# First attention: two matmuls into adjacent columns of one bank become one of two 64-column runs

## The chip, the cores and the metric

The kernel runs on one core of one Trainium2 chip. The metric is the device time of one execution in microseconds (us); the time given is the median of three runs.

## The reference, cut to what matters

The program is two transformer layers over 8 batches of 256 tokens of width 128. The first layer's attention has 16 heads of width 8 and relative positions, clipped at a distance of 64, on the keys and on the values. What the change touches is the last einsum pair here:

```python
rk = embK[idx]; rv = embV[idx]      # idx = clip(key - query, -64, 64) + 64
logits = einsum('bhqd,bhkd->bhqk', q, k) + einsum('bhqd,qkd->bhqk', q, rk)
w = softmax(logits, axis=-1)
out = einsum('bhqk,bhkd->bhqd', w, v) + einsum('bhqk,qkd->bhqd', w, rv)
```

Behind it come a mixture of experts, a causal attention and a feed-forward with 4-bit rounding, none of which the change touches.

## The kernel before, in words

The first attention is the function `attention_rel`. It takes the 8 batches in turn (`every_batch`: batch 0 by itself, a hardware loop over pairs, batch 7 by itself). A batch is cut in 16 units `u`; a unit is two of the 16 blocks of 16 queries (`j` and `j+1`) for one half `s` of the heads. 16 queries times 8 heads give the 128 rows of a tile, and the 256 keys come in two chunks `c` of 128.

Each engine runs the same list of steps `k`, each step working on units that lag behind by a fixed number:

- TensorE (`pe`, lines 486 to 625): at even `k` `scores` writes the scores of two units (L522 and L528); `turn` transposes the probabilities of unit `k-2` into a bank (L538, four transposes); `mix` of unit `k-3` (L561) multiplies them with the values; in between stand the projections of the next batch (L497 to L507, steps 3 to 5), `finish` of the last batch (L574 at step 9, L580 at step 10) and its `route` (L588 at step 14, L593 at step 15).
- ScalarE: exponentials with the row sums (L717), the copy of the transposed probabilities to SBUF (L724, the tile `pT`), the copies behind the projections.
- VectorE: row maxima of the scores (L800), then `diagonal`: from the bank of `mix` it multiplies 192 columns by a mask (L808) and sums them (L813); `finish` (L844 to L850) and `route` (L777 to L879) of the last batch.
- GpSimd: the power for the layer norms (L636), the widened queries (L652), the values for far keys `VF` (L659); in the last batch the scatter of tokens to the experts (L1076).

`mix` is the function that changes. For each of two blocks `j` and two key chunks `c` it goes through four parts of 32 rows. A part is a matmul with 32 weight columns (a quarter of `pT`), so that four parts stand side by side on the array, each on a tile of 128 rows and 32 columns, and write to 32 partitions each of the bank. What is multiplied are 64 columns of values (eight heads of 8) and 32 columns of the relative values, four queries of 8, shifted by the block and the part (`rv_at`). Where all keys of a chunk lie beyond the clip (`far`: the chunk 0 of the blocks from 12 on, the chunk 1 of the blocks below 4), the relative value is one constant, which `VF` holds already, and the second matmul falls away. The values `V`, the far values `VF` and the relative values all lie in one tile, `VT`, at the columns from 0, 512 and 1024.

Every f32 matmul is two passes in the trace, each with a weight load of its own. A unit whose blocks have no far chunk (`u` from 4 to 11) thus has 64 passes in its `mix`, 32 of 64 columns and 32 of 32; a unit at the edge (`u` below 4 or from 12) has 48, of which 16 have 32 columns. There are 64 units of each kind.

In `mix` TensorE waits for `pT` (ScalarE) and for the bank (VectorE's `masked`); at the end it raises `pv_done`, for which VectorE's `diagonal` and ScalarE's next copy into the same half of `pT` wait.

Of the kernel before, what the change touches and what calls it, by code (L numbers as in the profile page):

```python
# [20 lines left out]
P = 128  # L21
B, S = 8, 256
NT = B * S // P
TB = S // P
NH, DH = 16, 8
# [5 lines left out]
QT = QB // NQ  # L31
RT = P // NQ
V_AT, VF_AT, RV_AT = 0, 4 * P, 8 * P
RV_LEN = NJ * QB * DH
VT_LEN = RV_AT + 2 * RV_LEN
# [287 lines left out]
def attention_rel(nc, t, mem, tab, rt, banks):  # L323
# [11 lines left out]
    with ExitStack() as ctx:  # L335
        def sb(name, shape, dt=F32):
            return ctx.enter_context(nc.sbuf_tensor(name, shape, dt))

        def sem(name):
# [3 lines left out]
        W, WrT, EK, VT, v_edge, head_mask, pick = (  # L343
            tab[k] for k in ("W", "WrT", "EK", "VT", "v_edge", "head_mask", "pick"))
# [11 lines left out]
        V = VT[:, V_AT:V_AT + 4 * P].rearrange("p (n c d) -> p n c d", n=2, c=TB)  # L356
        VF = VT[:, VF_AT:VF_AT + 4 * P].rearrange("p (n c d) -> p n c d", n=2, c=TB)
# [6 lines left out]
        pT = sb("pT", [P, 2, 2, 2, P])  # L364
# [12 lines left out]
        S_bank, PT_bank, O_bank = banks[0:4], banks[4], banks[5:7]  # L377
# [7 lines left out]
        rows, sign, size = (tab[k] for k in ("mod_rows", "sign", "size"))  # L385
# [103 lines left out]
        def _(pe):  # L489
# [51 lines left out]
            def mix(b, par, u):  # L541
                s = u % 2
                if isinstance(b, int) and b == 0 and u == 0:
                    pe.wait_ge(rv_in, 2 * 16)
                if u == 0:
                    pe.wait_ge(vf_ready, b + 1)
                pe.wait_ge(pT_ready, b * UNITS + u + 3)
                pe.wait_ge(masked, b * UNITS + u + 1)
                for jj in range(2):
                    j = u - s + jj  # L550
                    order = (1, 0) if j >= 12 else (0, 1)
                    for n, c in enumerate(order):
                        far = (c == 0 and j >= 12) or (c == 1 and j < 4)
                        for part in range(NQ):
                            rows = slice(RT * part, RT * part + RT)
                            rv_at = RV_AT + c * RV_LEN + (NJ - 1 - j) * QB * DH + QT * DH * (NQ - 1 - part)
                            pairs = [(VF if far else V)[:, par, c, 64 * s:64 * s + 64]]
                            if not far:
                                pairs.append(VT[:, rv_at:rv_at + QT * DH])
                            for vals, at in zip(pairs, (0, 64)):  # L560
                                mm = pe.matmul(O_bank[u % 2][rows, jj * P + at:jj * P + at + (QT * DH if at else 64)],  # L561
                                               pT[:, u % 2, jj, c, rows], vals,
                                               start=(n == 0 and at == 0), stop=(n == 1), skip_group_check=True)
                mm.then_inc(pv_done, 1)

            def finish(b, k, last):
# [29 lines left out]
            def batch(b, par, first, last):  # L596
                for k in range(UNITS + (3 if last else 0)):
                    if k < UNITS and k % 2 == 0:
                        scores(b, par, k)
                    if behind(b, k, 2, first):  # L600
                        turn(*behind(b, k, 2, first))
                    if behind(b, k, 3, first):
                        bb, u = behind(b, k, 3, first)
                        mix(bb, par if k >= 3 else 1 - par, u)
                    if not last and k in PROJECT_AT:
                        project(b + 1, PROJECT_AT.index(k))
                    if not first and k in FINISH_AT:
                        finish(b - 1, FINISH_AT.index(k), last)
                    if last and k == RANKS_AT:
                        ranks(pe, rt, 0, A_bank)  # L610
                    if not first and k in ROUTE_AT:
                        route(b - 1, ROUTE_AT.index(k))
# [1410 lines left out]
```

## Time and profile before

| what | value |
|---|---|
| median of three runs | 990.96 us (988.14 to 992.35) |
| the profiled execution | 990.71 us |
| its span, first to last instruction | 988.9 us |
| `mix` (L561), first to last start | 54.5 to 470.0 us |
| TensorE busy in the span | 758.2 us, 77% |
| mean granted clock of TensorE | 0.867 |

The rest of the profiled execution's time, 1.8 us, lies outside of the span. In the trace an instruction has a start and a length; matmuls are pipelined and overlap, so a step's cost is read from its start to the start of the step behind it.

### The profile page before, as it was taken

What the parts mean: (1) busy time and instruction counts of PE and PEld (TensorE: products, weight loads), DVE (VectorE), ACT (ScalarE), POOL (GpSimd) and SP (SyncE); (2) the same over time, 40 slices, a digit from 0 to 9 for tenths busy, and PEclk for the clock granted to TensorE, in tenths of its full rate; (3) what the DMA queues carried; (4) which work ended last, traced back from release to release, by engine and by line L of the source; (5) the groups of instructions that cost most, each with busy time, mean ns of one, the idle gap of its engine ahead of it and who ended that gap; (6) DMA issues with size and microseconds to landing.
All of it is one profiled execution on the core that took longest, in us unless ns stands there. A gap on an engine that the chain in (4) does not pass through costs nothing. (4 is left out here: it accounts for less than half of the span.)

```text
span 988.9 us, 29317 instructions
## 1 busy us (share of the span) xinstructions
PE 758.2 (77%) x11771; PEld 547.3 (55%) x11771; DVE 565.1 (57%) x1347; ACT 430.7 (44%) x1114; POOL 283.8 (29%) x367
## 2 busy tenths in 40 slices
PE   0499989798997989898239999625878798777643
PEld 0278867677786868686127677413444454434332
DVE  3278565656565575686623323315557887797653
ACT  0166536454544546354012323124776675545210
POOL 0211111020111111104630000153678676454420
PEclk9899979889897989798559999856898998989765
DMA  7271101001010101001164423124222211200000
GB/s 222 49 256 12 19 8 18 11 13 14 8 19 7 16 8 19 9 9 30 50 168 90 117 69 107 35 53 110 76 76 75 68 31 54 65 6 7 6 11 5
DMA packets 113565, 50.04 MB, mean 51 GB/s; under 512 B 77380, under 2 KB 107076, under 8 KB 112708
## 3 DMA queue, kind: packets, MB, share of 16 engines
q1 hardware_dynamic: 102764, 38.69, 16.3%
q10 hardware_dynamic: 8624, 5.33, 1.8%
q0 software_dynamic: 2048, 4.20, 1.5%
q8 instruction: 94, 1.54, 0.7%
q14 instruction: 35, 0.29, 0.1%
HBM read 34.52 MB, written 13.66 MB: 49 GB/s over the span
## 5 line engine op out<-in xcount | busy, mean ns | idle before, releaser
L717 ACT ACTIVATE probs<-bank,negmax 128x256 f32<-128x256 f32 x256 | 118.7, 472 | 81.6 <-DVE negmax L800 74.7
L1858 DVE TENSOR_REDUCE L_negmax<-bank 128x2 f32<-128x512 f32 x128 | 87.8, 691 | 69.3 <-PE bank L1468 67.1
L561 PE MATMUL bank<-VT,pT 128*32 128x64 f32 (+1 forms) x7168 | 124.4, 218 | 3.0 <-DVE om L808 2.6
L724 ACT ACTIVATE pT<-bank 128x512 f32<-128x512 f32 x128 | 76.5, 598 | 103.1 <-PE bank L538 103.0
L561 PEld LDWEIGHTS bank<-VT,pT 128*32 128x32 f32 x7168 | 106.3, 114 | 26.7 <-issue 25.4
L800 DVE TENSOR_REDUCE negmax<-bank 128x2 f32<-128x512 f32 x128 | 87.5, 684 | 49.0 <-PE bank L528 48.5
L1651 POOL TENSOR_TENSOR L_pT_masked<-L_pT,causal 128x512 f32<-128x512 f32 x64 | 84.9, 1329 | 52.3 <-ACT L_pT L1770 52.3
L528 PE MATMUL bank<-EK,Qr 128*128 128x128 f32 (+1 forms) x512 | 93.6, 330 | 0.0
L528 PEld LDWEIGHTS bank<-EK,Qr 128*128 128x128 f32 x512 | 77.4, 205 | 23.4 <-issue 23.4
L522 PE MATMUL bank<-keys,Qc 64*128 64x256 f32 x512 | 79.2, 432 | 13.6 <-DMA Qr<-queries_dram 7.7
L538 PE MATMUL bank<-ident,probs 128*128 128x128 f32 x512 | 84.2, 290 | 4.2 <-ACT pT L724 4.2
L1770 ACT ACTIVATE L_pT<-bank 128x512 f32<-128x512 f32 x128 | 75.4, 597 | 18.2 <-PE bank L1493 17.2
L808 DVE TENSOR_TENSOR om<-bank,pick 128x192 f32<-128x192 f32 x128 | 45.3, 354 | 44.6 <-PE bank L561 40.0
L538 PEld LDWEIGHTS bank<-ident,probs 128*128 128x128 f32 x512 | 63.8, 150 | 9.7 <-issue 3.3
L813 DVE TENSOR_REDUCE o<-om 128x16 f32<-128x192 f32 x128 | 64.4, 503 | 4.4
L1468 PE MATMUL bank<-K,Q 96*128 96x256 bf16 x256 | 54.8, 300 | 15.7 <-DVE L_negmax L1858 11.5
L1493 PE MATMUL bank<-Q,K 120*128 120x256 bf16 x256 | 54.4, 297 | 15.6 <-ACT L_pT L1770 14.9
L1272 DVE TENSOR_TENSOR hT<-silu_gate,bank 128x320 f32<-128x320 f32 x64 | 30.5, 486 | 57.2 <-PE bank L1205 46.5
L522 PEld LDWEIGHTS bank<-keys,Qc 64*128 64x128 f32 x512 | 47.7, 201 | 23.5 <-issue 14.3
L636 POOL TENSOR_TENSOR route_rstd<-route_var,half_neg 128x2 f32<-128x2 f32 x16 | 11.2, 698 | 166.6 <-DVEq L860 139.1
L1241 ACT ACTIVATE silu_gate<-bank 128x320 f32<-128x320 f32 x64 | 27.2, 437 | 61.9 <-PE bank L1202 56.3
L717 ACT ACTIVATION_READ_ACCUMULATOR probs<-bank,negmax 128x1 f32 x256 | 51.9, 203 | 0.0
(238 smaller groups left out, 1260.3 us busy)
## 6 DMA issues: line engine op xcount, KB each, us to landing
Q<-qk_parts_dram SPq DMA_DIRECT2D x16, 288.0 KB
K<-qk_parts_dram SPq DMA_DIRECT2D x48, 96.0 KB
G<-mod_rows_dram SPq DMA_DIRECT2D x2, 2048.0 KB, 11.1
W_sb<-in_W12T SPq DMA_DIRECT2D x8, 512.0 KB, 4.5
Qr<-queries_dram SPq DMA_DIRECT2D x240, 4.0 KB
qk_parts_dram<-qk_parts SPq DMA_DIRECT2D x8, 384.0 KB, 2.7
expert_in<-zeros SPq DMA_DIRECT2D x8, 320.0 KB, 14.7
xe<-expert_in SPq DMA_DIRECT2D x8, 320.0 KB, 3.2
```

The source lines that it names most:

```text
L522: pe.matmul(S_bank[(u + s) % 4][:, jj * S:(jj + 1) * S], Qc[rows, j, :, :].rearrange("p q h -> p (q h)"), keys[rows, par, j // 4, :], star ...
L528: mm = pe.matmul(S_bank[(u + s) % 4][:, jj * S + lo:jj * S + hi], Qr[:, par, s, j, :, :].rearrange("p q h -> p (q h)"), EK[:, 240 - QB * j ...
L538: mm = pe.transpose(PT_bank[:, n * P:(n + 1) * P], probs[:, u % 4, jj, c * P:(c + 1) * P], ident[:])
L561: mm = pe.matmul(O_bank[u % 2][rows, jj * P + at:jj * P + at + (QT * DH if at else 64)], pT[:, u % 2, jj, c, rows], vals, start=(n == 0 an ...
L717: a = act.activation(probs[:, u % 4, jj, :], S_bank[u % 4][:, jj * S:(jj + 1) * S], ACT.Exp, bias=negmax[:, u % 4, jj:jj + 1], accum_out=s ...
L724: act.activation(pT[:, u % 2, :, :, :], PT_bank[:].rearrange("p (j c n) -> p j c n", j=2, c=2), ACT.Identity).then_inc(pT_ready, 1)
L800: dve.tensor_reduce(negmax[:, u % 4, :], S_bank[u % 4][:].rearrange("p (j n) -> p j n", j=2), AX.X, ALU.max, negate=True).then_inc(max_don ...
L813: dve.tensor_reduce(o8[:, par, s, j:j + 2, :], om[:, u % 2, :, :].rearrange("p j (g d) -> p j d g", d=DH), AX.X, ALU.add).then_inc(summed, 1)
L1468: mm = pe.matmul(S_bank[i % NS][:, c * S:(c + 1) * S], Q9[0:M_ROW, q % 3, h, c * P:(c + 1) * P], K9[0:M_ROW, q % 3, h, :], start=True, sto ...
L1651: pool.tensor_tensor(pM[:, at:at + 2, :, :], pT[:, at:at + 2, 0:4:3, :], causal[:].unsqueeze(1).broadcast_to([P, 2, 2, P]), ALU.mult).then ...
L1770: act.activation(pT[:, i % RING, :, :].rearrange("p n d -> p (n d)"), T_bank[(n - 1) % 2][:], ACT.Exp).then_inc(t_read, 1)
L1858: dve.tensor_reduce(negmax[:, i // MG % 2, :, i % MG], S_bank[i % NS][:].rearrange("p (c n) -> p c n", c=TB), AX.X, ALU.max, negate=True). ...
```

## The change

For a chunk that is not far, the two matmuls of a part become one. Its moving operand has two runs of 64 columns: the values and, `rv_at - v_at` columns further on in `VT`, the relative values. Its output are 128 adjacent columns of the bank. Of the second run the first 32 columns are those of before; the other 32 are neighbours in the table that land in columns 96 to 127 of the block's part of the bank, which nobody reads. For a far chunk the one matmul of 64 columns stays.

```diff
                             rv_at = RV_AT + c * RV_LEN + (NJ - 1 - j) * QB * DH + QT * DH * (NQ - 1 - part)
-                            pairs = [(VF if far else V)[:, par, c, 64 * s:64 * s + 64]]
-                            if not far:
-                                pairs.append(VT[:, rv_at:rv_at + QT * DH])
-                            for vals, at in zip(pairs, (0, 64)):
-                                mm = pe.matmul(O_bank[u % 2][rows, jj * P + at:jj * P + at + (QT * DH if at else 64)],
-                                               pT[:, u % 2, jj, c, rows], vals,
-                                               start=(n == 0 and at == 0), stop=(n == 1), skip_group_check=True)
+                            out = O_bank[u % 2][rows, jj * P:jj * P + 64 + (0 if far else 64)]
+                            if far:
+                                vals = VF[:, par, c, 64 * s:64 * s + 64]
+                            else:
+                                v_at = V_AT + (par * TB + c) * P + 64 * s
+                                vals = bass.AP(VT, v_at, [[VT_LEN, P], [rv_at - v_at, 2], [1, 64]])
+                                out = out.rearrange("p (k d) -> p k d", k=2)
+                            mm = pe.matmul(out, pT[:, u % 2, jj, c, rows], vals,
+                                           start=(n == 0), stop=(n == 1), skip_group_check=True)
                 mm.then_inc(pv_done, 1)
```

A unit without far chunks then has 32 passes of 128 columns; a unit at the edge has 16 of 128 and 16 of 64.

## Rows read from the trace of the kernel before

**Rows 1.** The page's 40 slices of the span: TensorE busy, granted clock, in tenths.

```profile
PE   0499989798997989898239999625878798777643
...
PEclk9899979889897989798559999856898998989765
```

**Rows 2.** TensorE's waits, 55 to 484 us: us in total, times, longest.

```profile
PE bank L588 <- DVE XN L879: 23.4, 7, 3.5
...
PE bank L538 <- ACT pT L724: 3.3, 7, 1.1
...
PE bank L505 <- ACTq L707: 2.8, 6, 0.5
```

**Rows 3.** L561 by form, 0 to 484 us: busy us, mean ns, idle before.

```profile
L561 PE MATMUL bank<-VT,pT 128*32 128x64 f32 x4096 | 120.5, 233 | 3.0 <-DVE om L808 2.6 <-issue 0.4
L561 PE MATMUL bank<-VT,pT 128*32 128x32 f32 x3072 | 94.5, 198 | 0.0
```

**Rows 4.** TensorE in order of time, batch 3: start us, length us, what.

```profile
233.58 0.60 PE L538 MATMUL bank<-ident,probs 128*128 128x128 f32 x4
234.11 0.99 PE L561 MATMUL bank<-VT,pT 128*32 128x64 f32 x64
235.04 1.13 PE L522 MATMUL bank<-keys,Qc 64*128 64x256 f32 x8
236.10 1.16 PE L528 MATMUL bank<-EK,Qr 128*128 128x128 f32 x8
```

**Rows 5.** TensorE in order of time, end of batch 3 and begin of batch 4.

```profile
248.83 1.31 PE L561 MATMUL bank<-VT,pT 128*32 128x64 f32 x48
250.07 1.02 PE L593 MATMUL bank<-WrT_sb,xnT 128*128 128x8 f32 x4
251.02 2.08 PE L522 MATMUL bank<-keys,Qc 64*128 64x256 f32 x8
253.03 2.08 PE L528 MATMUL bank<-EK,Qr 128*128 128x128 f32 x8
...
256.94 0.87 PE L561 MATMUL bank<-VT,pT 128*32 128x64 f32 x48
257.74 0.49 PE L522 MATMUL bank<-keys,Qc 64*128 64x256 f32 x2
```

**Rows 6.** L561 alone in slices of 0.1 us: TensorE busy, weight loads, granted clock.

```profile
239.55:239.65 0.10, 0.09 (x5) 0.09 (x9) 1.00 0.10 5
...
248.82:248.92 0.10, 0.09 (x4) 0.10 (x8) 0.50 0.00 0
```

**Rows 7.** TensorE in order of time, the projections of batch 3's step 4 and 5.

```profile
214.59 0.59 PE L501 MATMUL bank<-HT,WkT_sb 128*128 128x256 f32 x2
215.02 0.60 PE L538 MATMUL bank<-ident,probs 128*128 128x128 f32 x4
...
217.20 0.39 PE L507 MATMUL bank<-WqdT_sb,HT 128*128 128x128 f32 x2
217.42 0.39 PE L505 MATMUL bank<-WvT_sb,HT 128*128 128x128 f32 x2
```

**Rows 8.** TensorE in order of time, cut at 239.95 us: passes started until then.

```profile
239.56 0.59 PE L561 MATMUL bank<-VT,pT 128*32 128x64 f32 x32
```

**Rows 9.** VectorE in order of time, first and last of 29 lines, batch 3.

```profile
233.86 0.42 DVE L844 TENSOR_TENSOR gated<-bank,bo_b 128x256 f32<-128x256 f32 x1 [2.04 <-PE bank L580]
...
247.43 0.29 DVE L879 COPY XN<-stage 128x256 f32 x1
```

**Rows 10.** VectorE and GpSimd in order of time, end of the first attention.

```profile
482.44 0.17 DVE L783 TENSOR_SCALAR route_var<-route_mv 128x2 f32<-128x2 f32 x1
482.51 0.96 POOL L1076 DMA_INDIRECT expert_in<-XN,route_to  x1 [0.30 <-issue]
483.50 0.73 POOL L636 TENSOR_TENSOR route_rstd<-route_var,half_neg 128x2 f32<-128x2 f32 x1
```

## The prediction

> **What bounds the kernel now.** I read the page's slices first. TensorE is busy nine tenths and more through most of the slices in which the first attention runs, at the full clock but for a dip per batch [rows 1]. Then its waits: between 55 and 484 us the long ones are seven before L588, 23.4 us, one for each batch that is routed; six before L505 and seven before L538 are short [rows 2]. Outside of these places TensorE goes from one group of matmuls to the next, so a longer or shorter `mix` moves the batch one for one; inside them it doesn't.
>
> Next, L561 by form: 4096 passes of 64 columns and 3072 of 32 [rows 3]. The change leaves 1024 of the first form, turns 3072 into 128 columns and drops the 3072 narrow ones. Half of the passes of an ordinary mix go, but its columns rise: a full mix (64 passes, units 4 to 11) has 8 x 64 + 8 x 32 = 768 columns on each of the four tiles and gets 8 x 128 = 1024; an edge mix (48 passes) has 640 and gets 768. The question is whether a mix pays for passes or for columns.
>
> What a mix costs is its start to the next group's start: a full mix 235.04 - 234.11 = 0.93 us [rows 4], an edge mix 257.74 - 256.94 = 0.80 us at the full clock, 2.4 GHz, and 250.07 - 248.83 = 1.24 us at half of it, 1.2 GHz [rows 5]; the clocks stand in the slices of such mixes [rows 6].
>
> **The price of a pass.** Two passes of 256 columns take 215.02 - 214.59 = 0.43 us, two of 128 take 217.42 - 217.20 = 0.22 us [rows 7]. So an f32 pass costs 0.11 us for 128 columns and goes with the columns: 0.055 for 64, 0.028 for 32. The two mixes agree: the full one has 16 narrow passes more, four on each tile, and takes 0.13 us more, 0.03 each [rows 4, 5].
>
> The Trainium skill, "TensorE: Matmul & The Clock Gate", Back-to-back issue gap, gives 1 to 64 columns about the same 60 cycles and 128 columns 134. By that a narrow pass would cost what a 64-column one does, and joining them would be about free. The measured 0.03 against 0.055 us speaks against it, and the sum below goes by the rows.
>
> **A mix, before and after.** The four tiles run side by side, so a mix is the chain of one tile plus what is fixed. Fixed: four transposes of 0.11 us take 234.11 - 233.58 = 0.53 us until the mix begins [rows 4], so 0.09 us pass when the form of the tiles changes; and the four tiles start one behind the other: the first slice, of which the mix has 0.09 us, holds five starts, so 0.02 us or less from tile to tile [rows 6]; I estimate 0.04 us for the last tile. Together 0.13 us.
> - Full, now: 8 x 0.055 + 8 x 0.028 = 0.66, plus 0.13 = 0.79; measured 0.93. So 0.14 us are lost between passes. Edge, now: 8 x 0.055 + 4 x 0.028 = 0.55, plus 0.13 = 0.68; measured 0.80, lost 0.12. Edge at half clock: 2 x 0.55 + 0.13 = 1.23; measured 1.24, nothing lost. The loss thus comes where passes follow each other too quickly. And the first 32 passes of a full mix are all started after 0.39 us, about what their chain needs (0.33 + 0.05); the loss lies in the second half [rows 8].
> - Full, after: 32 passes, each twice as long. I take no loss: 8 x 0.11 + 0.13 = 1.01 us, **0.08 more**. Edge, after: 4 x 0.11 + 4 x 0.055 + 0.13 = 0.79, **no change**. Edge at half clock: 2 x 0.66 + 0.13 = 1.45, 0.21 more.
>
> No row shows a pass of two runs at a distance. Lower bound: as the 128 adjacent columns of L507, 0.11 us. Upper bound: as two passes of 64, which is 0.11 us by columns, plus the loss of today, 0.14 and 0.12 us a mix. I take the lower one, as the mix at half clock, whose passes come as far apart as they will at the full clock after the change, loses nothing. Less than nothing is the third rival below.
>
> The 32 unused columns cost nothing beyond the stream: VectorE reads the same 192 columns. No DMA, no other engine's instruction and no wait is added or moved.
>
> **How many mixes are on the path.** In batches 1 to 7 VectorE waits 2.04 us for L580 and then works through 29 lines up to the copy of XN with no wait for TensorE, 233.86 to 247.72 us [rows 9]; L588 behind that is TensorE's 3 us wait [rows 2]. L580 stands behind mix 7. So mixes 8 to 11 lie beside VectorE, 0.3 us more against a wait of over 3 us: hidden. Mix 2 of six batches lies before the 0.5 us wait at L505: hidden too. At the end the last four mixes feed a layer norm that is ready at 482.61 us, while GpSimd comes free of its scatter at 483.47 [rows 10]: 0.9 us of cover against four times 0.21.
>
> On the path are: full mixes, 8 in batch 0 (no routing there) and 4 in each of seven, **36**; edge mixes 8 in batch 0, seven in each of the next six (units 0, 1, 3 and 12 to 15) and 4 in the last, 54, of which the trace has about **9** at half clock (unit 12 of six batches, unit 13 of three) and **45** at the full one.
>
> Sum: 36 x 0.08 = 2.9 us; 45 x 0 = 0; 9 x 0.21 = 1.9 us, of which I count half, 0.9, as the half-clock stretch ends by itself and what is pushed out of it runs twice as fast (L522: 2.01 against 1.06 us [rows 4, 5]). Together +3.8 us on the profiled 990.71 us, 994.5 us. The profiled execution lies 0.25 us below the median of the runs shown, so the forecast for the median is **994.5 us**, 0.4% above it. The bound for telling a change from none is 0.5%, 5 us: 986.0 to 995.9.
>
> **Rivals.**
> - *The loss stays* (slower). If a pass of two runs opens its second run like a new pass, a mix keeps its 0.14 and 0.12 us: full +0.22, edge +0.11, so 36 x 0.22 + 45 x 0.11 + 1.9 = 14.8 us, 1005.5; with half of the loss, 999.5. For it: the loss is measured at full clock. Against: it is absent in the first 32 passes. It decides from 0.02 us a mix on, as 81 mixes then bring the 1.4 us still missing to 995.9.
> - *The pair is free* (no change). By the skill's page above, a narrow pass costs the same as a wide one: then a full mix now is 16 x 0.055 and after 8 x 0.11, nothing gained or lost, 991 us. The same comes out if another engine sets the pace. Against: the 0.03 us of a narrow pass, and the few waits of TensorE.
> - *The count of passes rules* (faster). 0.80 / 64 = 0.0125 us from start to start: with half of the starts a full mix would take 32 x 0.0125 + 0.20 = 0.60 us, 0.33 less, an edge mix 0.20 less; 36 x 0.33 + 45 x 0.20 = 21 us, 970 us. For it: the second half of a mix. Against: 48 passes at half clock take 1.24 us, so columns rule there.
> - *The dips fall otherwise.* The stretches at half clock differ from batch to batch in these slices [rows 1]; a batch that begins later may catch a longer or shorter one, some 2 us either way over seven batches by the 0.95 us that L522 alone loses in one.
>
> **How the numbers follow.** Forecast 0.55 (of it four fifths within 0.5%, one fifth above, by the dips); the loss stays 0.22; the pair is free 0.15; the passes rule 0.08. Slower by over 0.5%: 0.11 + 0.22 = 0.33. Same: 0.44 + 0.15 = 0.59. Faster: 0.08. The range goes from the free pair less a dip's worth, 990, to half of the loss and a dip, 1001; it leaves out the passes' case and the whole loss. The forecast's own range is 992 to 997.
>
> **What would show it.** Right: L561 with 3072 passes of 128 columns and 1024 of 64; a full mix of 1.01 us, an edge mix of 0.80, 1.45 at half clock; TensorE's wait before L588 shorter by some 0.2 us a batch; L580 of batch 7 later by about 4 us. Wrong: a full mix below 0.93 (passes rule) or over 1.1 us (the loss stays); an unchanged batch with longer mixes (another engine set the pace).

## The result, and the profile after

The changed kernel takes 988.26 us (median of 20 runs, 983.82 to 993.43), the kernel before 990.97 us in as many: a ratio of 0.9971, 95% interval 0.9957 to 0.9984, so 2.7 us or 0.3% **faster**. The forecast was 994.5 us with a range from 990 to 1001; the change came out on the other side of zero, 1.7 us below the range. All ratios here leave out runs more than 1.5% above the fastest of their kernel, which concerns one kernel alone: two of the twelve runs of "units 4 to 11" below, with which its ratio of means would be 0.9971 and not 0.9951.

The passes are as forecast. L561 is L564 now; by form, from 0 to 484 us (busy us, mean ns, idle before) against [rows 3]:

```profile
L564 PE MATMUL bank<-VT,pT 128*32 128x128 f32 x3072 | 122.6, 283 | 2.0 <-DVE om L810 2.0
...
L564 PE MATMUL bank<-VT,pT 128*32 128x64 f32 x1024 | 40.3, 232 | 0.0
```

And so is the price of a mix. TensorE in order of time in batch 3 (start us, length us), a full mix as in [rows 4]:

```profile
235.68 0.60 PE L538 MATMUL bank<-ident,probs 128*128 128x128 f32 x4
236.21 1.08 PE L564 MATMUL bank<-VT,pT 128*32 128x128 f32 x32
237.22 1.13 PE L522 MATMUL bank<-keys,Qc 64*128 64x256 f32 x8
```

From start to start it takes 237.22 - 236.21 = 1.01 us, against 0.93 before and 1.01 forecast. What was not forecast stands at the end of the same batch, which answers to [rows 5]:

```profile
249.87 0.65 PE L590 MATMUL bank<-ident,stage 128*128 128x128 f32 x2 [3.20 <-DVE XN L881]
250.31 1.06 PE L538 MATMUL bank<-ident,probs 128*128 128x128 f32 x4
251.30 1.51 PE L564 MATMUL bank<-VT,pT 128*32 128x128 f32 x32
252.74 0.90 PE L595 MATMUL bank<-WrT_sb,xnT 128*128 128x8 f32 x4
253.57 1.13 PE L522 MATMUL bank<-keys,Qc 64*128 64x256 f32 x8
254.63 1.16 PE L528 MATMUL bank<-EK,Qr 128*128 128x128 f32 x8
...
257.56 0.87 PE L564 MATMUL bank<-VT,pT 128*32 128x128 f32 x32
258.36 0.49 PE L522 MATMUL bank<-keys,Qc 64*128 64x256 f32 x2
```

An edge mix at the full clock takes 0.80 us (257.56 to 258.36), as before. The one behind the wait for L590 takes 252.74 - 251.30 = 1.44 us at half clock, 0.2 more than before and as forecast. But L522 behind it takes 254.63 - 253.57 = 1.06 us and L528 1.00: the full clock is back already. Before, both ran at half clock in this batch, 2.01 and 1.87 us [rows 5].

The granted clock shows it for the whole program, in tenths in the page's slices, against [rows 1]:

```profile
PE   0599989799897989896249999427888898777643
...
PEclk9899979989998999998569999855988998989765
```

and for single batches, the first mix of one to the first mix of the next (its length in us; busy us and instructions of PE, PEld, DVE, ACT and POOL; the granted clock as a share of 2.4 GHz; the DMA's share and GB/s). Before, batches 1 to 6:

```profile
98.64:152.06 53.42, 48.90 (x1116) 40.30 (x1115) 32.80 (x85) 26.96 (x86) 7.92 (x10) 0.90 0.11 13
152.06:209.09 57.03, 49.52 (x1116) 40.81 (x1115) 32.69 (x85) 27.14 (x86) 7.92 (x10) 0.88 0.11 13
209.09:261.71 52.62, 48.12 (x1115) 39.69 (x1114) 33.05 (x85) 26.92 (x86) 7.92 (x10) 0.94 0.11 13
261.71:318.36 56.65, 49.48 (x1115) 40.76 (x1114) 32.60 (x85) 27.14 (x86) 7.94 (x10) 0.88 0.11 13
318.36:370.99 52.63, 48.13 (x1115) 39.71 (x1114) 33.09 (x85) 26.93 (x86) 7.91 (x10) 0.94 0.11 13
370.99:424.78 53.79, 49.09 (x1116) 40.50 (x1115) 32.15 (x81) 27.07 (x87) 7.21 (x9) 0.90 0.11 13
```

After:

```profile
99.14:153.35 54.21, 50.08 (x732) 40.15 (x731) 32.55 (x85) 27.11 (x86) 7.92 (x10) 0.91 0.10 12
153.35:210.85 57.50, 50.12 (x731) 40.05 (x730) 32.65 (x85) 27.16 (x86) 7.92 (x10) 0.91 0.10 12
210.85:262.33 51.48, 47.35 (x731) 38.07 (x730) 33.34 (x85) 26.95 (x86) 7.92 (x10) 0.97 0.11 12
262.33:318.38 56.05, 48.91 (x731) 39.09 (x730) 33.39 (x85) 27.12 (x86) 7.93 (x10) 0.94 0.10 12
318.38:368.31 49.93, 45.80 (x732) 36.82 (x731) 33.39 (x85) 26.97 (x86) 7.93 (x10) 1.00 0.11 13
368.31:419.77 51.46, 47.12 (x732) 37.82 (x731) 32.15 (x81) 27.04 (x87) 7.21 (x9) 0.97 0.11 13
```

The two batches at whose end the hardware loop turns around are some 4 us longer in both. Where the clock stays about as it was (the first), the batch is 0.8 us longer; where it rises, the batch is shorter, by 2.7 us in the fifth, which has no dip at all. The scatter behind the attention (L1078) starts 4.7 us earlier, 453.3 against 458.0 us. Of that 3 us are gone again at the end of the span, 987.2 against 988.9, by longer half-clock stretches in the second attention, which the change doesn't touch (between 700 and 800 us the granted clock is 0.88, against 0.93 before). So single profiles are not enough here; the mean clock of all runs is better: it is 0.875 with the change and 0.867 before (the mean over the 30 runs of before that the first four experiments share). As the clock has two levels, a share of 0.0075 more means 2 x 0.0075 x 988 = 15 us less at half clock.

TensorE's waits from 55 to 484 us, against [rows 2]:

```profile
PE bank L590 <- DVE XN L881: 22.7, 7, 3.4
...
PE bank L505 <- ACTq L709: 3.2, 7, 0.5
...
PE bank L538 <- ACT pT L726: 2.1, 7, 0.9
```

The seven waits before L590 are 0.1 us shorter each, where 0.2 was forecast; the mix ahead of them is 0.08 us longer, and another 1.2 us is gone from the waits before L538. The L580 in the steps of batch 7 (L582 now), forecast to come 4 us later, comes earlier: at 441.61 us, against 446.29.

### The profile page after: what moved, and what is told of

Read it like the earlier page. It is cut to its first block and busy times, and to the rows that moved or that the text cites. A ratio compares the mean times of both kernels' runs of the same rounds, so it can differ in the third digit from the quotient of the medians.

```text
span 987.2 us, 23173 instructions
## 1 busy us (share of the span) xinstructions
PE 763.6 (77%) x8699; PEld 539.5 (55%) x8699; DVE 566.3 (57%) x1347; ACT 431.6 (44%) x1114; POOL 283.9 (29%) x367
## 5 line engine op out<-in xcount | busy, mean ns | idle before, releaser
L564 PE MATMUL bank<-VT,pT 128*32 128x128 f32 (+1 forms) x4096 | 130.4, 271 | 2.0 <-DVE om L810 2.0
L564 PEld LDWEIGHTS bank<-VT,pT 128*32 128x32 f32 x4096 | 102.0, 114 | 25.6 <-issue 23.7
L528 PE MATMUL bank<-EK,Qr 128*128 128x128 f32 (+1 forms) x512 | 90.7, 322 | 0.0
L528 PEld LDWEIGHTS bank<-EK,Qr 128*128 128x128 f32 x512 | 74.9, 199 | 22.8 <-issue 22.8
L522 PE MATMUL bank<-keys,Qc 64*128 64x256 f32 x512 | 77.3, 423 | 12.8 <-DMA Qr<-queries_dram 6.5
L538 PE MATMUL bank<-ident,probs 128*128 128x128 f32 x512 | 82.9, 287 | 2.9 <-ACT pT L726 2.9
L1470 PE MATMUL bank<-K,Q 96*128 96x256 bf16 x256 | 57.3, 313 | 15.7 <-DVE L_negmax L1860 11.3
L538 PEld LDWEIGHTS bank<-ident,probs 128*128 128x128 f32 x512 | 62.8, 148 | 11.1 <-issue 6.2
L522 PEld LDWEIGHTS bank<-keys,Qc 64*128 64x128 f32 x512 | 46.7, 196 | 26.3 <-issue 17.9
```

The costliest lines, as they stand in the source:

```text
L522: pe.matmul(S_bank[(u + s) % 4][:, jj * S:(jj + 1) * S], Qc[rows, j, :, :].rearrange("p q h -> p (q h)"), keys[rows, par, j // 4, :], star ...
L528: mm = pe.matmul(S_bank[(u + s) % 4][:, jj * S + lo:jj * S + hi], Qr[:, par, s, j, :, :].rearrange("p q h -> p (q h)"), EK[:, 240 - QB * j ...
L538: mm = pe.transpose(PT_bank[:, n * P:(n + 1) * P], probs[:, u % 4, jj, c * P:(c + 1) * P], ident[:])
L564: mm = pe.matmul(out, pT[:, u % 2, jj, c, rows], vals, start=(n == 0), stop=(n == 1), skip_group_check=True)
L1470: mm = pe.matmul(S_bank[i % NS][:, c * S:(c + 1) * S], Q9[0:M_ROW, q % 3, h, c * P:(c + 1) * P], K9[0:M_ROW, q % 3, h, :], start=True, sto ...
```

## The experiments

Two theories were on the table after the result. **Theory 1**: the joined edge mix behind the wait, at half clock, is what shortens the half-clock stretches. **Theory 2**: the joined full mixes do it, by a longer batch or a shorter wait ahead of L588. A third possibility was that the stretches are beside the point and the joined form saves time in itself.

**Which units are joined.** Nine kernels keep both forms and choose by the unit; the conditions differ, the rest of the diff is the same:

```diff
-                            pairs = [(VF if far else V)[:, par, c, 64 * s:64 * s + 64]]
+                            if u == 12:
+                                out = O_bank[u % 2][rows, jj * P:jj * P + 64 + (0 if far else 64)]
...
+                            else:
+                                pairs = [(VF if far else V)[:, par, c, 64 * s:64 * s + 64]]
```

Units 0 to 3 and 12 to 15 (`not 4 <= u < 12`):

> Joined matmuls in the edge mixes alone (units 0 to 3 and 12 to 15), full mixes as before. Theory 1 (the joined edge mix behind the wait at L588 goes with shorter stretches at half clock): full mixes 0.93 us, edge mixes 0.80 us, half-clock stretches of the routed batches as short as with the whole change (about 40 us in all between 135 and 470 us, against 68 before), so 2.9 us better than the whole change: about 985.4 us, ratio to before 0.994 to 0.995. Theory 2 (the longer full mixes shift the batch and shorten the wait, and that shortens the stretches): stretches as before, 68 us, time 991 us.

Units 4 to 11 (`4 <= u < 12`):

> Joined matmuls in the full mixes alone (units 4 to 11). Theory 1: the price of the full mixes with nothing for it, 36 x 0.08 = +2.9 us, half-clock stretches as before (about 68 us): 994 us. Theory 2: the stretches shorten as with the whole change (about 40 us): 988 us. Both: full mixes 1.01 us.

Unit 12 alone:

> Joined matmuls in unit 12 alone, the first mix behind the wait at L588. Theory 1 in its narrow form: most of the shortening of the half-clock stretches is there, 986 to 988 us. If the later edge mixes matter too: between that and 991. Theory 2: 991 us, stretches about 68 us.

Unit 11 alone, units 4 to 10, units 11 and 12, and unit 1 as a control:

> Joined matmuls in unit 11 alone, the last mix ahead of the wait for L588. It is 0.08 us longer, and as VectorE's chain sets the end of the wait, TensorE's idle time there falls from 3.32 to 3.20 us, at no price on the path. Theory 2a (the shorter idle time ahead of L588 is what makes the full-only kernel faster: some batches then have no stretch at half clock): mean clock 0.873 to 0.877, time 986 to 988.5 us. Theory 2b (it takes the other full mixes too): 991 us, mean clock 0.867.

> Joined matmuls in units 4 to 10, not in 11: idle time ahead of L588 3.32 us as before, price on the path 35 x 0.08 = 2.8 us. Theory 2a: 993 to 995 us, mean clock 0.867. Theory 2b: 987 to 989 us, mean clock 0.874.

> Joined matmuls in units 11 and 12, the mixes ahead of the wait and behind it, with nothing to pay on the path. Theory 1 and 2a together: at least as good as either alone, 984 to 987 us, better than the changed kernel. Otherwise 988 and more.

> Control: joined matmuls in unit 1 alone, an edge mix that is neither ahead of the wait nor behind it; 16 passes less a batch as in the kernel with unit 12 alone. Theory 1: 991 us, mean clock 0.867. If any batch with fewer instructions is faster: 987 to 989 us, as with unit 12.

Measured, each against the kernel before on the same chip (whose mean clock was 0.865 to 0.867):

| joined in | median us | ratio to before | 95% interval | mean clock |
|---|---|---|---|---|
| all (the change) | 988.26 | 0.9971 | 0.9957 to 0.9984 | 0.875 |
| edge units | 986.42 | 0.9958 | 0.9937 to 0.9979 | 0.875 |
| unit 12 | 987.88 | 0.9964 | 0.9941 to 0.9986 | 0.877 |
| units 11 and 12 | 986.90 | 0.9942 | 0.9920 to 0.9963 | 0.877 |
| unit 1 | 995.70 | 1.0031 | 1.0013 to 1.0048 | 0.866 |
| unit 11 | 991.23 | 0.9987 | 0.9969 to 1.0006 | 0.868 |
| units 4 to 10 | 993.15 | 1.0010 | 0.9986 to 1.0034 | 0.867 |
| units 4 to 11 | 987.29 | 0.9951 | 0.9921 to 0.9982 | 0.875 |

Unit 12 alone gives all that the eight edge units together give, within the intervals, and unit 1, which joins as many passes, gives nothing (it is 3 us slower, which no theory expected). Where it loses them its trace shows: TensorE at the end of batch 2, where the loop turns around,

```profile
194.40 1.02 PE L604 MATMUL bank<-WrT_sb,xnT 128*128 128x8 f32 x4
198.02 1.64 PE L522 MATMUL bank<-keys,Qc 64*128 64x256 f32 x5 [2.60 <-ACT probs L728]
200.96 1.22 PE L522 MATMUL bank<-keys,Qc 64*128 64x256 f32 x3 [1.30 <-issue]
202.11 2.07 PE L528 MATMUL bank<-EK,Qr 128*128 128x128 f32 x8
```

From the start of L604 to that of L528 it takes 7.72 us here and 7.42 at the other loop end, against 6.04 and 5.73 before (L593 to L528): 3.4 us in all, as a second stop comes within L522. The kernel with unit 12 alone has the same stop (7.59 us at both ends in its trace) and is faster all the same. It is the mix behind the wait, then, as theory 1 has it. TensorE in the kernel with unit 12 alone, batch 3:

```profile
249.61 0.69 PE L599 MATMUL bank<-ident,stage 128*128 128x128 f32 x2 [3.10 <-DVE XN L890]
...
251.08 1.48 PE L565 MATMUL bank<-VT,pT 128*32 128x128 f32 x32
252.49 0.61 PE L604 MATMUL bank<-WrT_sb,xnT 128*128 128x8 f32 x4
253.03 1.14 PE L522 MATMUL bank<-keys,Qc 64*128 64x256 f32 x8
```

As in the changed kernel, L522 behind the mix has the full clock again. This isn't so in every batch, and the traces show when. The 15 traces without the six matmuls that are taken up below have six waits ahead of L588 each that another batch follows, 90 in all; in six of the traces mix 12 is the longer one (the change, the edge units, unit 12, units 11 and 12, and two kernels with a wide pair that come next). By where the stretch at half clock begins, seen from the first matmul behind the wait, it lasts (of several stretches, the first):

| it begins | mix 12 as before | longer mix 12 |
|---|---|---|
| from 0.62 us ahead to 0.13 us behind | 23 waits, 6.8 us once, else 10.2 or 13.7 | 19 waits, 3.4 us in each |
| earlier | 20 waits, 10.2 or 13.7 us | 14 waits, 10.2 us, once 13.7 |
| later | 7 waits, 6.8 to 13.7 us | none |
| no stretch | 4 waits | 3 waits |

So it isn't the position alone that makes the stretch short: at the same position it is short with the longer mix and never with the shorter one. And where it begins earlier, the longer mix doesn't help.

Theory 2a is not borne out by unit 11: its wait fell to 3.20 us as expected, and the time stayed, 0.9987 with 1 within the interval. Theory 2b is not borne out by units 4 to 10 (a ratio of 1.0010, where it expected 987 to 989 us). But the full mixes together were faster against every expectation of theory 1; that is taken up below.

**The columns or the passes.** In the next kernel the two matmuls stay two, and the second is 64 columns wide as the joined one's second run; first in all units, later in unit 12 alone:

```diff
-                                pairs.append(VT[:, rv_at:rv_at + QT * DH])
+                                pairs.append(VT[:, rv_at:rv_at + 2 * QT * DH])
...
-                                mm = pe.matmul(O_bank[u % 2][rows, jj * P + at:jj * P + at + (QT * DH if at else 64)],
+                                mm = pe.matmul(O_bank[u % 2][rows, jj * P + at:jj * P + at + 64],
```

> Still two matmuls for a part, but the second is 64 columns wide like the joined one's second run, 32 of them unread: passes of before, columns of after. If a mix pays for its columns and the change saves the loss between passes: a full mix of 16 x 0.055 + 0.13 = 1.01 us without a loss, up to 1.15 with the loss of 0.14; an edge mix 0.79 to 0.91. If a pass had a floor of 64 columns: 0.93 and 0.80 as before. For the time: with stretches as before 36 x 0.08 to 0.22 and 45 x 0 to 0.11, 994 to 1004 us; with stretches as after 5 us less.

999.88 us, a ratio of 1.0070 (1.0037 to 1.0103), at a mean clock of 0.876. TensorE with a full and an edge mix of this kernel:

```profile
79.92 1.17 PE L561 MATMUL bank<-VT,pT 128*32 128x64 f32 x64
81.02 1.14 PE L522 MATMUL bank<-keys,Qc 64*128 64x256 f32 x8
...
95.80 0.97 PE L561 MATMUL bank<-VT,pT 128*32 128x64 f32 x48
96.70 1.13 PE L522 MATMUL bank<-keys,Qc 64*128 64x256 f32 x8
```

A full mix takes 1.10 us, an edge mix 0.90: of the loss of 0.14 and 0.12 us some 0.09 and 0.11 stays as long as the passes are as many, and it is gone when they are joined. So the step of the prediction by which joining saves the loss is shown, and with it that here a pass of 32 columns costs less than one of 64: widening it cost 0.17 us in a full mix.

> Unit 12 alone: still two matmuls a part, the second 64 columns wide, so the 48 passes of before with the columns of the joined form; at half clock the mix takes 1.44 us, as joined. If the gain of unit 12 comes with the longer, wider mix behind the wait: 986 to 989 us, mean clock 0.874 to 0.877. If it comes with the fewer passes and weight loads: 991 to 992 us, mean clock 0.867.

987.53 us, 0.9965 (0.9951 to 0.9978), mean clock 0.875. The passes are those of before, the columns those of the change, and the gain is there in full. TensorE in its batch 2:

```profile
192.01 1.06 PE L538 MATMUL bank<-ident,probs 128*128 128x128 f32 x4
193.00 1.53 PE L561 MATMUL bank<-VT,pT 128*32 128x64 f32 x48
194.46 0.65 PE L593 MATMUL bank<-WrT_sb,xnT 128*128 128x8 f32 x4
```

The mix takes 1.46 us at half clock, and L593 behind it, 1.02 us long at half clock [rows 5], is done in 0.65: the clock rises within it. The fewer passes, instructions and weight loads are not what unit 12 gains by: the gain is there as soon as the mix behind the wait is as long as the joined one. How large it is by itself is known only to a few us: the loop ends take 5.56 and 5.53 us in this trace, 2 us less each than with the joined unit 12, and yet this kernel gains no more.

**The price without the dips.** Three kernels put six f32 matmuls into TensorE's wait ahead of L588, into columns of a bank that are free there and that nobody reads; otherwise they are the kernel before, the changed one and the one with joined edge units:

```diff
                 if k == 2:
+                    pe.wait_ge(y_biased, b + 1)
+                    for n in range(6):
+                        pe.matmul(A_bank[:, 0:S], ident[:], EK[:, 0:S], start=True, stop=True)
                     pe.wait_ge(r_ready, b + 1)
```

> The kernel before, with six f32 matmuls of 256 columns that nobody reads (2.6 us) in TensorE's wait in front of L588, so that the stretches at half clock behind it should go. Theory 1+2 (the change moved the time through these stretches): half-clock time between 135 and 470 us from 61 us to under 25; a batch period of about 49.5 us, 52.5 at the two ends of the loop; time 968 to 975 us. If the stretches cost little: 985 us and more.

> The changed kernel with the same six matmuls in the wait. If the joined matmuls have the price that the prediction worked out and the stretches at half clock hid it: 2.9 us slower than the kernel before with the same matmuls (2 to 4 us), about 0.3%. If the joined form saves time in itself: 2 us or more faster than that kernel.

> Joined edge mixes, full mixes as before, and the same six matmuls in the wait. With the stretches gone the edge mixes gain nothing: within 1 us of the kernel before with the six matmuls, and 3 us faster than the changed kernel with them.

Measured: 975.90 us (0.9829, interval 0.9810 to 0.9847), 974.62 us (0.9832, 0.9810 to 0.9855) and 972.72 us (0.9807, 0.9789 to 0.9825). **All three beat both kernels by over 1%.** The first is just above the 968 to 975 us expected of it. Batch 0, batch 1 and batch 3 of each, in the same columns as above; the kernel before with the six matmuls:

```profile
54.70:100.30 45.60, 44.20 (x1106) 36.27 (x1106) 34.99 (x87) 26.63 (x84) 6.53 (x8) 1.00 0.34 93
100.30:150.00 49.70, 47.94 (x1130) 39.54 (x1130) 33.43 (x85) 26.99 (x86) 7.93 (x10) 1.00 0.12 14
206.80:256.40 49.60, 47.89 (x1127) 39.55 (x1126) 33.37 (x85) 26.97 (x86) 7.94 (x10) 1.00 0.12 14
```

the changed kernel with them:

```profile
54.60:98.90 44.30, 43.92 (x719) 35.30 (x718) 34.99 (x87) 26.59 (x84) 6.53 (x8) 1.00 0.35 95
98.90:148.90 50.00, 48.64 (x748) 39.02 (x746) 33.47 (x85) 27.06 (x86) 7.92 (x10) 1.00 0.11 13
203.40:253.40 50.00, 48.65 (x747) 39.05 (x748) 33.44 (x85) 27.03 (x86) 7.93 (x10) 1.00 0.11 13
```

and the one with joined edge units:

```profile
54.20:97.90 43.70, 43.32 (x979) 35.92 (x980) 34.97 (x87) 26.63 (x84) 6.53 (x8) 1.00 0.36 102
97.90:147.50 49.60, 47.85 (x1001) 39.52 (x1001) 33.37 (x85) 26.96 (x86) 7.92 (x10) 1.00 0.12 14
202.00:251.70 49.70, 47.97 (x1004) 39.60 (x1005) 33.47 (x85) 27.05 (x86) 7.92 (x10) 1.00 0.12 13
```

With the clock at 1.00 in all of them, a routed batch is 0.3 to 0.4 us longer with joined full mixes, four times the 0.08 us of the prediction, and the same with joined edge mixes. With the 0.6 us of batch 0 and 0.3 to 0.4 in each of the other seven that makes about 3 us by the rows, for which the prediction had 2.9. In the times the changed kernel's ratio is 0.0025 above the third's, 2.5 us, but with five runs each the two intervals overlap. The expectation that the changed kernel be slower than the first of the three by as much was missed: they are level. So was the one that the third be within 1 us of the first: it is 3.2 us faster. The rows say where: batch 0 is 1.3 us shorter (and 1.9 in the third), and at the two loop ends the time from the last group of `route` to L522 is 3.3 and 3.5 us, against 5.0 and 4.8 in the first. Both are stretches of code met for the first time or jumped to, and the changed kernel has fewer instructions; that loading them is the cause was only argued, not tried, and unit 1 speaks against fewer passes being enough: it has fewer than before and longer loop ends. Without the six matmuls the loop ends are alike, 3.4 and 3.1 us before, 3.5 and 3.3 after.

**A longer batch by itself.** One matmul that nobody reads ahead of L574, 0.32 us a batch:

```diff
                     pe.wait_ge(a_free, 3 * B + 1 if last else 3 * (b + 3) + 1)
+                    pe.matmul(A_bank[:, 0:192], ident[:], EK[:, 0:192], start=True, stop=True)
```

> The kernel before with one f32 matmul of 192 columns that nobody reads in front of L574, once a batch: 0.32 us more on TensorE's path in seven batches, as much as four joined full mixes, with no pass joined. If the longer batch alone moves the half-clock stretches: faster than before, 987 to 989 us, mean clock 0.874. If it takes the joined passes: +2.2 us, 993.5 us, mean clock 0.867.

999.00 us, 1.0064 (1.0049 to 1.0080), mean clock 0.863: slower by 6.4 us, and further than either expectation. The loop ends are 1.2 and 1.3 us longer here (4.6 and 4.4 us); with the 2.2 us of the matmul that makes 4.7 of the 6.4. A longer batch by itself doesn't raise the clock.

**The full mixes once more.** In halves, and the whole again beside them:

> Joined matmuls in units 8 to 11, which lie beside VectorE's chain in the routed batches; price on the path only in batch 0, 0.3 us. If the half of the full mixes that is hidden carries the gain of the full-only kernel: 985 to 988 us. If that kernel's gain is of no part but of the batch's length as a whole, or chance: 991 to 992 us.

> Joined matmuls in units 4 to 7, all on the path: price 32 x 0.08 = 2.6 us. If this half carries the gain of the full-only kernel: 986 to 989 us. Otherwise 993 to 995 us.

> The full-only kernel once more, beside its two halves on the same chip. If its gain is real: ratio 0.993 to 0.998. If it was chance: 1.001 to 1.004, the price of 2.9 us.

Units 8 to 11: 992.07 us, 1.0002 (0.9986 to 1.0017), mean clock 0.867. Units 4 to 7: 992.68 us, 0.9996 (0.9977 to 1.0015), 0.869. All eight: 988.24 us, 0.9970 (0.9944 to 0.9996), 0.874. So the gain came twice, though the times of that kernel spread from 981.5 to 994.3 us and the second interval ends just below 1, and no part has it alone. In the traces it looks otherwise than unit 12's: the stretches there are none shorter than 6.8 us, but some batches have none at all (batch 3 in the first trace of this kernel, batches 3 and 5 in the second, batch 3 with units 4 to 7, batch 5 in the changed kernel). The trace of before and those with unit 11, units 8 to 11, units 4 to 10 or the extra matmul have a dip in each batch. Over all 90 waits, six of the 40 that last 3.06 to 3.22 us have no stretch, and one of the 50 longer ones: the shorter wait may have its part in it, but unit 11, which has it, shows no gain clear of noise.

## Why the prediction was wrong

- **What bounds the kernel, and the price of a mix: right.** 1.01 us for a full mix (forecast 1.01), 0.80 for an edge mix (0.79), 1.44 at half clock (1.45); columns are paid for and passes are not, and joining saves the loss. That mixes 8 to 11 are hidden is borne out by the batch with the clock at 1.00, which is 0.3 to 0.4 us longer and not 8 x 0.08 = 0.6.
- **The sum: the full mixes' term held, the half-clock term had the wrong sign.** 36 x 0.08 = 2.9 us is about 3 by the rows and 2.5 by the times, the latter not clear of noise. For the mixes at half clock the prediction had 9 x 0.21, half of it counted, +0.9 us, "as the half-clock stretch ends by itself". That is the step that failed. The stretch doesn't end by itself at a given time: its end moves with what TensorE does in it, as the table above shows, 3.4 us with the longer mix where it is 6.8 and more with the shorter one. The mix behind the wait is 0.2 us longer, and in return L522 and L528 behind it run at full clock in many batches. Unit 12 alone is worth -3.6 us (0.9964 of 991.4), where the prediction had a cost. A small slip beside it: with the profiled execution 0.25 us below the median, the sum gives 994.8 us for the median and not 994.5.
- The parts don't add up to the whole: the edge units alone bring 4.2 us (0.9958), the full ones 3.0 to 4.9, both together 2.7. From the whole, -2.7 us less the 2.5 to 3 us of the full mixes leaves some -5.5 us for the rest, where +0.9 us had been forecast; unit 12 covers -3.6 of it. What the joined full mixes add by the batches without a dip is shown in its size (their kernel is 3 to 5 us faster in spite of their price) and not settled in its cause: neither the shorter wait of unit 11, nor a longer batch, nor either half of them does it.
- **The rival of the dips** was named, with "some 2 us either way", as chance from batch to batch. It was a systematic effect of the change, seen in the mean of its runs, and nearly twice as large with unit 12 alone.
- The other rivals: the loss doesn't stay, the pair is not free and the count of passes doesn't rule, each by the durations above. The Trainium skill, "TensorE: Matmul & The Clock Gate", Back-to-back issue gap, has about the same 60 cycles for 1 to 64 columns. For these f32 passes that doesn't hold, as the wide pair shows: 0.17 us more for 32 columns more in each of 32 passes, eight to a tile.

## What to carry to other kernels

Before costing an edit on TensorE, look at where its clock dips, and price separately what the edit does to the first work behind each dip: two tenths of a microsecond there outweighed the price of all the longer full mixes. Where the engine waits a few microseconds for a chain of another engine, matmuls that nobody reads, placed in the wait, can keep the clock up: six of them brought 1.7% here, six times what the change did, though each of the two loop ends became 1.6 to 1.8 us longer with them. And where a kernel's time depends on such dips, compare the mean clock of many runs, not the span of one profile.

## What the runs showed of the hardware

- A difference of 0.2 us in the first mix behind a 3.3 us wait goes with the full clock's return a few microseconds earlier: in batch 3 of the changed kernel L590 starts at 249.87 us and L522, at 253.57, runs at 2.4 GHz, 3.7 us on; before, L588 started at 247.78 us and L522 and L528 still ran at 1.2 GHz, until 254.90 us, 7.1 us on. The same was seen with 48 passes in the mix as with 32, though not in every batch of either; in which, the table of the 90 waits says.
- The Trainium skill, "TensorE: Matmul & The Clock Gate", HAM oscillation — how this bites in real kernels, tells of waits for DMA of some 3 to 5 us between bursts of matmuls that throw the clock back at every tile. The trace of before agrees, with a stretch at half clock at each of its waits ahead of L588, and so do the six unread matmuls: the clock of the batches they were put in went from 0.88 to 0.94 up to 1.00, but for those in which the loop turns around. The changed kernel differs in batch 5, whose wait of 3.20 us has no stretch.
- What TensorE loses where the loop turns around doesn't follow the number of passes. From the start of the last group of `route` to L528 it is 6.04 and 5.73 us before, 5.90 and 5.78 with 3072 passes less, 7.24 and 7.06 with one matmul more, 7.72 and 7.42 with unit 1 joined. What it goes by was not tried.
